# An eight-value attention on one core: two steps of maxima and scores in a row, then one whole value product

**Profiler page.** How to read it: one execution, slowest core, us unless ns; L and a number is a source line. 1 busy time by engine, 2 the same in 40 slices (tenths; PEclk the granted TensorE clock), 3 DMA queues, 4 the chain that set the end, 5 groups by cost and what they waited for, 6 DMA issues and landing times.

```text
span 556.5 us, 8575 instructions
## 1 busy us (share of the span) xinstructions
PE 518.1 (93%) x3402; PEld 183.7 (33%) x3402; DVE 350.9 (63%) x567; ACT 331.6 (60%) x438; POOL 178.9 (32%) x180
## 2 busy tenths in 40 slices
PE   6998898999999999999999869999999999999996
PEld 4543333243343432222223333333333333332233
DVE  6777886228434998999512286777777777772121
ACT  2445778564215357888966466666657667655153
POOL 5014545320000000000202227655666655665120
PEclk9998999999999999999999999999999999999999
DMA  5431640000000321000000000000000000000001
GB/s 164 130 97 42 182 118 2 1 0 0 0 1 0 103 69 38 15 18 24 2 14 2 0 15 0 15 2 15 14 1 16 1 16 1 1 1 0 1 0 38
DMA packets 20825, 16.11 MB, mean 29 GB/s; under 512 B 2305, under 2 KB 19890, under 8 KB 20786
## 3 DMA queue, kind: packets, MB, share of 16 engines
q1 hardware_dynamic: 19298, 13.87, 8.9%
q10 hardware_dynamic: 1488, 1.70, 0.9%
HBM read 10.85 MB, written 4.72 MB: 28 GB/s over the span
## 4 chain that ended last, share of the span: by engine, by line
PE 75%; DVE 16%; ACT 5%; issue 2%; DMA 1%; SPq 0%; POOL 0%; DVEq 0%; ACTq 0%
PE ps L1476 11%; DVE neg_max L974 10%; PE ps L1457 8%; PE ps L843 6%; PE ps L792 4%; PE ps L1385 4%; PE ps L570 4%; PE ps L1426 4%; PE ps L481 3%; PE ps L826 3%; PE ps L1526 3%; PE ps L565 3%; PE ps L1212 2%; PE ps L1465 2%; PE ps L1197 2%
## 5 line engine op out<-in xcount | busy, mean ns | idle before, releaser
L974 DVE TENSOR_REDUCE neg_max<-ps 128x1 bf16<-128x512 f32 (+3 forms) x256 | 134.5, 585 | 15.9 <-PE ps L798 7.1
L1008 ACT ACTIVATE big<-ps 128x1024 f32<-128x1024 f32 (+1 forms) x112 | 106.1, 967 | 30.6 <-PE ps L826 30.5
L1624 DVE TENSOR_REDUCE neg_max<-ps 128x2 bf16<-128x1024 f32 x64 | 78.5, 1229 | 32.3 <-PE ps L1426 32.3
L1556 ACT ACTIVATE big<-ps 128x1024 f32<-128x1024 f32 x64 | 65.4, 1023 | 27.9 <-PE ps L1465 25.9
L1665 POOL TENSOR_TENSOR hid<-hid,big 128x1024 f32<-128x1024 f32 x32 | 75.4, 2355 | 8.5 <-ACT big L1556 6.2
L1476 PE MATMUL ps<-big,w_ada 128*64 128x512 f32 x256 | 69.0, 617 | 1.0 <-DVE big L1635 1.0
L1665 POOL TENSOR_TENSOR hid<-big 128x1024 f32<-128x1024 f32 x16 | 42.0, 2627 | 68.3 <-ACT big L1556 68.3
L843 PE MATMUL ps<-big,v_pad 128*32 128x256 f32 (+3 forms) x656 | 62.1, 454 | 0.5
L1055 POOL COPY v_pad<-v_all 128x128 f32<-128x128 f32 x16 | 4.6, 294 | 162.3 <-PE ps L843 85.1
L792 PE MATMUL ps<-k_pad,q_st 64*128 64x512 f16 (+3 forms) x256 | 43.6, 345 | 10.7 <-DVE neg_max L974 7.8
L826 PE MATMUL ps<-q_exp,k_pad 64*128 64x512 f16 (+3 forms) x256 | 41.5, 341 | 1.4 <-ACT q_exp L998 0.8
(11 more groups left out here) (227 smaller groups left out, 825.6 us busy)
## 6 DMA issues: line engine op xcount, KB each, us to landing
k_pad<-stacked SPq DMA_DIRECT2D x56, 32.0 KB, 1.9
w_pair<-in_L_cond_W_qkv SPq DMA_DIRECT2D x8, 192.0 KB, 2.8
stacked<-hid SPq DMA_DIRECT2D x8, 128.0 KB, 2.4
stacked<-q_hi SPq DMA_DIRECT2D x8, 128.0 KB, 2.3
stacked<-k_hi SPq DMA_DIRECT2D x8, 128.0 KB, 2.4
q_st<-stacked SPq DMA_DIRECT2D x2, 384.0 KB, 3.4
w_up<-in_L_cond_W SPq DMA_DIRECT2D x3, 256.0 KB, 3.2
w_down<-in_L_cond_W SPq DMA_DIRECT2D x3, 256.0 KB, 3.5
```

What stands on the lines that cost most here:

```text
L974: nc.vector.tensor_reduce(neg_max[:, i % 2, t, at:at + 1], ps[:, self.max_bank(m, h), self.max_place(ts, t)], AX_X, ALU.max, negate=True). ...
L1008: nc.scalar.activation(probs[:, i % 2, e:GH:2, at:at + n], ps[:, bank:bank + 2, 0:n], ACT.Exp, scale=self.scale).then_inc(self.exp_done.se ...
L1556: nc.scalar.activation(probs3[:, u % 2, :, k, :], ps[:, bank:bank + 2, :], ACT.Exp, scale=DW ** -0.5).then_inc(exp3_done, 1)
L1624: nc.vector.tensor_reduce(neg_max3[:, u % 2, t, :, 0], ps[:, bank:bank + 2, :], AX_X, ALU.max, negate=True).then_inc(max3_taken, 1)
```

**Starting point.**

| | before |
|---|---|
| median of 3 runs | 558.42 us (558.24 to 558.71) |
| profiled execution | 558.21 us, span 556.5 us |
| TensorE products (PE) busy | 518.1 us, 93% |
| VectorE (DVE) busy | 350.9 us, 63% |
| ScalarE (ACT) busy | 331.6 us, 60% |
| chain that ended last | PE 75%, DVE 16%, ACT 5% |
| maxima (DVE, line 974), both eight-value attentions | 256 instructions, 134.5 us |
| products with the values (PE, line 843), both attentions | 656 instructions, 62.1 us |

**Task.**

```python
def _L2_cond_ref(x, c, ...):          # H = 128, NH = 16, DH = 8
    xm = _modulate(_ln(x), sh_msa, sc_msa)
    q = (xm @ Wq + bq).reshape(B, S, NH, DH)
    k = (xm @ Wk + bk).reshape(B, S, NH, DH)
    v = (xm @ Wv + bv).reshape(B, S, NH, DH)
    q = q / DH
    w = jnp.einsum('bqhc,bkhc->bhqk', q, k)
    w = jax.nn.softmax(w, axis=-1)
    y = jnp.einsum('bhqk,bkhc->bqhc', w, v).reshape(B, S, H)
    x = x + g_msa[:, None, :] * (y @ Wo + bo)
    ...
```

**Patch.** In the attention without a mask, the products with the values are no longer spread over seven steps. After every second step (maxima, scores, maxima, scores) comes one product of all 512 columns with one block of values, so that blocks 0 to 3 follow steps 1, 3, 5 and 7. The last block of a group thus moves from step 6 to behind the scores of step 7, which come after the turning of the maxima. On ScalarE the copy of the output moves from before to behind the last exponential of the group. The attention with the mask keeps its order.

```diff
                     return
-                value = ((0, 1, 0), (1, 2, 0), (1, 2, 1), (2, 2, 0), (2, 2, 1), (3, 2, 0), (3, 2, 1), None)
                 for s in range(self.slots):
                     maxima(1)
                     if s == self.slots - 1:
                         self.pe_turn(pe, i + 1)
                     self.pe_scores(pe, i, s)
-                    if value[s]:
-                        self.pe_values(pe, i - 1, *value[s])
+                    if s % 2:
+                        self.pe_values(pe, i - 1, s // 2)
...
                     self.act_turn(act, i + 1)
-                    if i:
+                    if i and self.causal:
                         self.act_output(act, i - 1)
                     self.act_exp(act, i, self.slots - 1)
+                    if i and not self.causal:
+                        self.act_output(act, i - 1)
```

**Estimate beforehand.** The prediction took the stage as tied between VectorE and TensorE: four pairs of 2.62 us plus 0.54 make a group 11.02 us against 10.44; five times 0.58 plus 0.2 give about 3.1 us more, so 561.5 us (559.6 to 563.2).

**Effect.**

| | before | changed |
|---|---|---|
| median | 558.51 us (558.24 to 558.71) | 565.38 us (565.12 to 566.37) |
| profiled execution | 558.21 us, span 556.5 us | 566.37 us, span 564.7 us |
| products with the values (PE), both eight-value attentions | 656 instructions, 62.1 us | 512 instructions, 57.3 us |
| idle of VectorE ahead of the maxima, both attentions | 15.9 us | 19.4 us |
| a group of the second attention, turning to turning | 10.44 us | 11.58 us |

The account below looks back on a forecast made before the run.

Parts of the forecast that it names:

- the length of the first reduction: In each pair of steps, VectorE's first bank takes 0.62 us (6.81 over 11), within a pair of about 2.62 us.
- the pair with the turning: Last pair of a group: about 2.62 us in series plus the turning, 0.32 and 0.22 us (0.54 us).
- the end of the stage: Sixth group, whose last steps have no maxima: perhaps 0.2 us more; nothing given for what follows.
- moving ScalarE's copy of the output behind the last exponential: On ScalarE: takes 0.6 us from before the last exponential, which is not on the path.
- Longer products: On TensorE: fewer, longer products save time, but in steps where it waits for VectorE.
- The route to a shorter time: Tie looser than read: the 0.65 us stall of each of six groups vanishes, about 554.5 us; faster 0.08.
- the tie: Maxima products start only when VectorE has taken the previous step's first bank; VectorE goes on only when they are done.

**Why the prediction named the mechanism and missed the size.**

The prediction was 561.5 us (559.6 to 563.2); the kernel took 565.38 us, against 558.51 before. The forecast said that whole products would make TensorE and VectorE wait for each other in turn. That mechanism and the direction were right, the size less than half of what was measured: 3.1 us forecast, 6.9 measured by the medians, 7.42 in this stage of the trace.

**The main cause** is a series of waits between TensorE and VectorE, once in every pair of steps. The maxima products of a step (scores of which VectorE takes the maxima) need VectorE to have taken the first bank of the step before, and VectorE needs those products. With half products, 256 columns in 0.57 us, a step of TensorE (0.23 + 0.31 + 0.57 = 1.11 us) fits into VectorE's two reductions (1.20 us), and inside a group VectorE does not wait; it waited once in a group, for 0.65 us, behind the one whole product. A whole product holds TensorE for 1.00 us, the next maxima come late, and VectorE runs dry in every pair of steps. The pair then takes 2.72 us instead of 2.39, although neither engine fills it: TensorE's own work in it is 2.14 us (2.72 less 0.58 of idle time), VectorE's four reductions 2.40. With the reductions cut to half the keys in the changed kernel, TensorE and ScalarE unchanged, the pair fell to 2.45 us and the group from 11.58 to 10.52: VectorE's first reduction stands in one series with TensorE's products, instead of beside them. With whole products alone, the last block and the copy where they were before, the stage was longer by 5.23 of the 7.42 us.

**Step that failed: the length of the first reduction.** The prediction added up a pair as the time from the first maxima products to VectorE's start (0.43 us), VectorE's first reduction, the hand-over, the second maxima and scores (0.53) and the whole product (1.00). For the reduction it took 0.62 us, the mean over a row of eleven (6.81 us). In the series TensorE waits for the end of one reduction, and the chain of the changed kernel gives that 0.70 us. A pair is thus 0.43 + 0.70 + 0.05 + 0.53 + 1.00 = 2.71 us, not 2.62, which is about 0.4 us in each group of four pairs.

**Step that failed: the pair with the turning.** The last pair of a group also holds the turning, the products that hand a group's maxima on to its queries. For it the prediction added only the turning's own 0.54 us, 3.16 in all; the pair took 3.44 (from 242.62 to 246.06 us). Of the 0.28, about 0.1 are the longer reduction, 0.07 a later start of VectorE (0.50 us behind the maxima products instead of 0.43), and 0.11 lie on TensorE between the second maxima and the values: 1.18 us (243.88 to 245.06), where the sum had 0.53 and 0.54. Three product starts there follow a change of product shape, each after about 0.32 us, where the sum counted two. Both steps together put a group at 11.58 us instead of 11.02.

**Step that failed: the end of the stage.** The prediction gave 0.2 us for the sixth group, without working it out, and nothing for what follows. The sixth group cost 0.78: the last block of the group before now follows its first turning, so that its first maxima come 0.99 us later, its own last half block has left it (0.54 less), and its six steps with maxima take 0.33 us more in all. The stretch behind its turning cost 1.48 us. There the last block of values, about 1 us, is no longer done ahead of the turning; it stands between the last scores of one group and the first values of the next, and pushes the copy of the output that these values wait for. With the sixth group alone back in the old order, that stretch was 14.47 us, as before, instead of 15.94; with whole products but the last block in step 6 it was 14.45; with the copy alone put back it stayed at 15.94. So the moved block makes it, not the copy.

The sum by the trace: 0.58 for the first group, 4.58 for the four steady groups, 0.78 and 1.48, together 7.42 us. The prediction had five times 0.58 and 0.2. Of the 4.3 us that it missed, the four steady groups are 2.3, the end 1.5 and the sixth group 0.6. That the first group cost just the 0.58 us forecast is chance: its interval begins ahead of the first pairs and has no values behind its turning.

**What held, and how far.** The prediction said that moving ScalarE's copy of the output behind the last exponential would change nothing, since that exponential is not on the path. Inside a group the moved copy is off the path. But put back into its old place it made a group 0.31 us longer, because it then waits for the moved block, and the last exponential behind it came onto the path; and at the end of the stage the first values wait for the copy in either place. Longer products did save TensorE time (514.6 us busy against 518.1 in the whole kernel), and the saving went into waits: the idle time ahead of its maxima products rose from 10.7 to 22.7 us. The route to a shorter time, that the tie is looser than the code says, did not happen: the tie showed as at least 0.58 us of idle time in TensorE in every pair.

What is open: whether half products after all eight steps, with the last in step 7, would keep the groups at the old length; it was not tried. The run with whole products alone has a median (565.53 us, executions from 563.65 to 568.03) no shorter than the changed kernel's, although its stage is 2.2 us shorter by the trace. In its profiled execution 2.2 us were lost ahead of the stage, to a transfer and a lower granted clock in layer 0; its other executions have no trace.

**What to carry to other kernels.**

Where two engines hand each other small banks, count the longest stretch between two hand-overs, not the sum of work: here a saving on TensorE of about 0.14 us for each pair of half products (two of 0.57 against one of 1.00 us) cost 0.33 us, since the longer product no longer fitted into the other engine's slack. For a series of waits take the time of one instruction by itself, from its start to the start of what waits for it, and not the pace of a row. And when the last piece of a group moves behind the start of the next, price the end of the loop by itself, where nothing else fills the gap.

**What the runs showed of the hardware.**

A reduction of 512 elements out of PSUM lasts 0.68 us in the record of each, but in a row one follows another every 0.60 us (four take 2.49 us); an engine that waited for the end of one was held for 0.70 us from its start. One of 256 elements lasts 0.42 us. The Trainium skill, "Perfetto Trace Analysis", section "Optimizing Scalar/DVE Operations", says that the profiled latency holds about twice the overhead that keeps the engine busy, as the acknowledgement of the write overlaps with the next instruction; the traces agree in kind, with 0.08 us between record and pace.

Scores follow maxima products, of the same shape of weights, after 0.23 us; values follow scores, the turning follows maxima, and scores follow the turning, each a change of shape, after about 0.32 us. The Trainium skill, "TensorEngine Tiling (Array Packing)", section "Key Properties", says that a change of the tiling mode drains the engine; the 0.09 us between the two fit that, though no run here took the change of shape apart from other causes.

A whole block of values, four products of 512 columns in float32, held TensorE for 1.00 us, and half of it, four of 256 columns, for 0.57 us, so two halves cost 0.14 us more than the whole.
